# A two-layer graph network on one core: 128x512 tiles, a first pass whose triangle grows block by block, split features held in SBUF, row sums in PSUM, and an unrolled program

### What is the reference?

```python
def reference(x, adj, item_feat, W_item, b_item, W_user, b_user, W, b):   # x 10000x128, adj 10000x10000, f32
    h = maximum(layernorm(x), 0)
    x = x + relu(adj @ (item_feat @ W_item.T + b_item) + h @ W_user.T + b_user)
    h = maximum(layernorm(x), 0)
    adj1 = adj + eye(N)
    d = adj1.sum(axis=1) ** -0.5
    x = x + (d[:, None] * adj1 * d[None, :]) @ (h @ W.T + b)
    return x
```

### What does the change do?

The whole kernel is rewritten. Row blocks and chunks become 512 and 128 (19 row blocks of 512 and one of 272, 79 chunks, the last of 16 rows). A load brings a unit of two chunks, 128x1024, into one of seven buffers instead of 125x2000 into one of four. What is known of layer 2 grows by one block per row block, up to 16, so the second pass loads 216 blocks again, not 240. All layer-1 features are held split (`h_high`, `h_low`), and 16 blocks of layer 2; nothing is split afresh. 114 block pairs of layer 1 are native, all of layer 2 is split (before: 168 of layer 1 and 20 of layer 2). The native features are put into parts of `s_high` and `s_low` that are not yet taken. Row sums are added in PSUM, in 800 additions of 1024 columns instead of 400 of 2000. Layer-2 features of blocks 16 to 18 go through DRAM. The loops (`Fori`) are gone: each engine's program is written out. Features of layer 1 are all split before the first product.

```diff
-ROWS = 125
+P = 128
 CHUNKS = 4
-BLOCK = ROWS * CHUNKS
-GROUP = CHUNKS * BLOCK
-SECTION = 4
-SLOTS = 4
-PARTED = 12
-HELD = [6, 8, PARTED, PARTED, PARTED]
-FRESH = [(), (), (), (12, 13, 14, 16), (12, 13, 14, 16)]
+BLOCK = P * CHUNKS
+BLOCKS = 20
+CHUNKS_OF_ALL = 79
+UNITS = 40
+UNIT = 2 * BLOCK
+RAW = 7
+RING = 4
+HELD = 16
+NATIVES = [14, 13, 12, 11, 10, 9, 9, 8, 7, 6, 5, 4, 3, 2, 1, 0, 0, 0, 0, 0]
+NATIVE_ORDER = list(range(18, 4, -1))
...
+def known(b):
+    return min(b, HELD)
...
+def all_units():
+    out = []
+    splits = natives = 0
+    for phase in (1, 2):
+        for b in range(BLOCKS):
+            for g in column_blocks(b) if phase == 1 else range(known(b), BLOCKS):
+                split = phase == 2 or g not in native_blocks(b)
+                for u in (2 * g, 2 * g + 1):
+                    out.append(Unit(len(out), phase, b, u, split, splits if split else natives,
+                                    phase == 2 or g < known(b)))
...
-        h_high = sb("h_high", [ROWS, PARTED * CHUNKS * F], F32R)
-        h_whole = sb("h_whole", [ROWS, WHOLE * CHUNKS * F])
-        s_high = sb("s_high", [ROWS, PARTED * CHUNKS * F], F32R)
-        adj_high = [sb(f"adj_high{i}", [ROWS, HALF], F32R) for i in range(RING)]
-        adj_sb = [sb(f"adj{i}", [128, GROUP]) for i in range(SLOTS)]
-        acc = sb("acc", [128, GROUP])
+        h_high = sb("h_high", [P, CHUNKS_OF_ALL * F], F32R)
+        h_low = sb("h_low", [P, CHUNKS_OF_ALL * F], F32R)
+        s_high = sb("s_high", [P, HELD * CHUNKS * F], F32R)
+        adj_high = [sb(f"adj_high{i}", [P, UNIT], F32R) for i in range(RING)]
+        adj_sb = [sb(f"adj{i}", [P, UNIT]) for i in range(RAW)]
+        acc = bank("acc", UNIT)
...
+            def take_low(t):
+                dve.wait_ge(highs_made, t.n + 1)
+                if t.n >= RING:
+                    dve.wait_ge(lows_used, t.n - RING + 1)
+                dve.tensor_tensor(low(t), raw(t), high(t).bitcast(F32), ALU.subtract).then_inc(lows_made, 1)
...
+            def row_sum(t, k):
+                dve.wait_ge(raw_in[t.slot], landed(t.loads))
+                if k == 0:
+                    if t.b:
+                        dve.wait_ge(S["fold_made"], done(t.b - 1))
+                    dve.tensor_copy(acc[:, 0:t.cols], raw(t)).then_inc(row_sums, 1)
+                else:
+                    dve.wait_ge(row_sums, t.at)
+                    dve.tensor_tensor(acc[0:t.rows, 0:t.cols], acc[0:t.rows, 0:t.cols], raw(t), ALU.add).then_inc(
+                        row_sums, 1)
...
+            def high_products(z, features, t, first, starts):
+                w = width(t.b)
+                for i, _ in enumerate(t.parts):
+                    for k in range(2):
+                        last = pe.matmul(z[:, 0:w], chunk(features[k], first + i)[0:t.rows, :],
+                                         high(t)[:, i * w:(i + 1) * w], start=starts and i == 0 and k == 0, stop=False)
+                return last
+
+            def low_products(z, features, t, first, ends):
+                w = width(t.b)
+                for i, _ in enumerate(t.parts):
+                    last = pe.matmul(z[:, 0:w], chunk(features[0], first + i)[0:t.rows, :],
+                                     low(t)[:, i * w:(i + 1) * w], start=False,
+                                     stop=ends and i == len(t.parts) - 1)
+                return last
```

More of the change, by code:

```diff
@@ L3 @@
 from contextlib import ExitStack
+from dataclasses import dataclass
 F32 = mybir.dt.float32
@@ L39, in done, with landed @@
     return n + 1
-def stored(n):
-    return 16 * (n + 1)
-def loaded(n):
+def landed(n):
     return 16 * n
[L52 to L66, removed]
@@ L69, in halves_until, with width @@
[L69 to L101, removed]
+def width(b):
+    return BLOCK if b < LAST else REST
@@ new lines, in chunks, with spans, native_blocks, g @@
+def chunks(b):
+    return [(c, P) for c in range(CHUNKS)] if b < LAST else [(0, P), (1, P), (2, EDGE)]
+def spans(b):
+    return [(P, 0, CHUNKS * F)] if b < LAST else [(P, 0, 2 * F), (EDGE, 2 * F, 3 * F)]
+def known(b):
+    return min(b, HELD)
+def native_blocks(b):
+    return NATIVE_ORDER[:NATIVES[b]]
+@dataclass
+class Unit:
+    at: int
+    phase: int
+    b: int
+    u: int
+    split: bool
+    n: int
+    second: bool
+    @property
+    def g(self):
+        return self.u // 2
+    @property
+    def rows(self):
+        return EDGE if self.u == UNITS - 1 else P
+    @property
+    def parts(self):
+        return [CHUNKS_OF_ALL - 1] if self.u == UNITS - 1 else [2 * self.u, 2 * self.u + 1]
+    @property
+    def cols(self):
+        return len(self.parts) * width(self.b)
+    @property
+    def slot(self):
+        return (PIECES + self.at) % RAW
+    @property
+    def loads(self):
+        return (PIECES + self.at) // RAW + 1
+    @property
+    def ring(self):
+        return self.n % RING
@@ new lines, in lead, with column_blocks @@
+def lead(b, g):
+    if g in native_blocks(b):
+        return 34 - 23
+    return (54 if g < known(b) else 27) - 46
+def column_blocks(b):
+    last = [b - 1 if 1 <= b <= HELD else 0]
+    left = [g for g in range(BLOCKS) if g not in last]
+    fresh = [g for g in left if g >= known(b)]
+    first = ([g for g in fresh if g in native_blocks(b)] or fresh)[:1]
+    left = [g for g in left if g not in first]
+    share = sum(lead(b, g) for g in left) / len(left)
+    out, have = list(first), 0
+    for i in range(len(left)):
+        best = min(left, key=lambda g: (abs(have + lead(b, g) - share * (i + 1)), g))
@@ L102, in column_blocks @@
         left.remove(best)
-        lead += tensor_lead(best, section)
+        have += lead(b, best)
         out.append(best)
     return out + last
[L108 to L124, removed]
@@ L127, in natives_before @@
[L127 to L137, removed]
+def all_units():
[8 more added lines that the diff above has]
+                                    phase == 2 or g < known(b)))
+                    splits += split
+                    natives += not split
+    return out
@@ L138, in gnn_two_layers @@
+PLAN = all_units()
+FIRST_PASS = [[t for t in PLAN if t.phase == 1 and t.b == b] for b in range(BLOCKS)]
+SECOND_PASS = [[t for t in PLAN if t.phase == 2 and t.b == b] for b in range(BLOCKS)]
+SUMMED = sum(t.phase == 1 for t in PLAN)
+def gnn_two_layers(nc, x, adj_main, adj_edge, adj_rest, adj_corner, item_t, w_item_t, b_item4, w_user_t, b_user,
+                   w_out_t, b_out4, out):
     ctx = ExitStack()
@@ L276, in whole_block @@
[L276 to L285 removed]
+        whole_in = [sem(f"whole_in{i}") for i in range(len(h_tmp))]
+        raw_in = [sem(f"raw_in{i}") for i in range(RAW)]
+        highs_made = sem("highs_made")
@@ new lines, in gnn_two_layers, with chunk, whole_of, adj_of @@
+        STAGES_DMA = ("xu_in", "xr_in", "x1_stored", "part_stored", "s_stored", "s_back", "out_stored")
+        S = {n: sem(n) for n in STAGES + STAGES_DMA}
+        block = ctx.enter_context(nc.Block())
+        def chunk(features, j):
+            return features[:, j * F:(j + 1) * F]
+        def whole_of(g):
+            k = NATIVE_ORDER.index(g)
+            i = HELD - 1 - k // 2
+            return (s_high, s_low)[k % 2][:, i * CHUNKS * F:(i + 1) * CHUNKS * F].bitcast(F32)
+        def adj_of(t):
+            if t.b < LAST:
+                return adj_main[t.b, t.u] if t.rows == P else adj_edge[t.b]
+            return adj_rest[t.u] if t.rows == P else adj_corner
@@ L288, in _, with raw, high, low @@
+        def raw(t):
+            return adj_sb[t.slot][0:t.rows, 0:t.cols]
+        def high(t):
+            return adj_high[t.ring][0:t.rows, 0:t.cols]
+        def low(t):
+            return adj_low[t.ring][0:t.rows, 0:t.cols]
+        def second_at(e):
+            return (s_high, s_low, e * CHUNKS * F) if e < HELD else (h_high, h_low, (e - HELD) * CHUNKS * F)
         @block.sync
@@ L428, in apply_norm @@
+                for c, rows in chunks(k):
+                    last = act.activation(chunk(normed, c)[0:rows, :], chunk(src, c)[0:rows, :], ACT.Identity,
+                                          bias=shift[key][0:rows, c:c + 1], scale=rstd[key][0:rows, c:c + 1])
                 last.then_inc(S[signal], 1)
-            def scale_s(e, split):
-                act.wait_ge(S["sup_bias"], done(e + 1))
-                for c in range(CHUNKS):
-                    last = act.activation(normed[:, c, :], normed[:, c, :], ACT.Copy, scale=dcur[:, c:c + 1])
-                last.then_inc(S["s_scaled"], 1)
-                act.wait_ge(S["s_scaled"], done(e + 1))
-                to = s_high[:, bass.ts(e, CHUNKS * F)] if split else s_whole[:, bass.ts(e - PARTED, CHUNKS * F)]
-                act.activation(to, normed[:, :, :].rearrange("p c f -> p (c f)"), ACT.Copy).then_inc(S["s_high"], 1)
@@ L476, in pass1 @@
+                    if k == 39 and b:
                         store_x1(b - 1)
[L477 to L488 removed]
@@ new lines, in _ @@
+            for g in range(BLOCKS):
```

(201 more changed lines are left out.)

863 lines of the change are left out of this document (350 added, 513 removed).

### What does the profiler show before the change?

How to read it: one execution, slowest core, us unless ns; L and a number is a source line. 1 busy time by engine, 2 the same in 40 slices (tenths; PEclk the granted TensorE clock), 3 DMA queues, 4 the chain that set the end, 5 groups by cost and what they waited for, 6 DMA issues and landing times.

```text
span 2466.5 us, 32243 instructions
## 1 busy us (share of the span) xinstructions
PE 2423.4 (98%) x9692; PEld 1762.9 (71%) x9692; DVE 2116.9 (86%) x2151; ACT 1098.4 (45%) x1313; POOL 176.2 (7%) x149
## 2 busy tenths in 40 slices
PE   8999999999999999999999999999999999999998
PEld 5555566656766776877877877778567877787877
DVE  6999989888989898999999978879458888888887
ACT  2222233322433343444444433434236776776765
POOL 0101011100110011010010000000000000000000
PEclk9999999999999999999999999999999999999999
DMA  7888877787677677666566554655599999999997
GB/s 278 315 306 315 299 289 272 289 290 279 234 268 268 231 259 266 212 242 239 207 247 235 189 213 159 249 206 200 204 356 373 381 387 384 376 384 371 385 367 286
DMA packets 107689, 697.41 MB, mean 283 GB/s; under 512 B 12374, under 2 KB 15318, under 8 KB 107620
## 3 DMA queue, kind: packets, MB, share of 16 engines
q1 hardware_dynamic: 93456, 660.72, 73.0%
q0 software_dynamic: 6080, 20.49, 2.5%
q10 hardware_dynamic: 8084, 15.37, 1.8%
HBM read 681.16 MB, written 15.36 MB: 282 GB/s over the span
## 4 chain that ended last, share of the span: by engine, by line
PE 82%; DMA 9%; DVE 4%; issue 3%; ACT 2%; SPq 0%; DVEq 0%; ACTq 0%; POOL 0%; POOLq 0%
PE z L769 24%; PE z L780 18%; PE z L781 18%; PE z L782 18%; DMA adj<-in_adj_t 9%; DVE adj_low L629 3%; ACT adj_high L444 1%; PE ps_s L820 1%; PE z L870 1%; PE ps_r L794 1%; PE ps_d L802 1%; DMA bu<-in_b_user 1%; DVE normed L702 0%; PE ps_h L789 0%; PE ps_u L789 0%
## 5 line engine op out<-in xcount | busy, mean ns | idle before, releaser
L444 ACT ACTIVATE adj_high<-adj 125x1000 fp32r<-125x1000 f32 x912 | 919.1, 1035 | 983.7 <-DMA adj<-in_adj_t 476.3
L629 DVE TENSOR_TENSOR adj_low<-adj,adj_high 125x1000 fp32r<-125x1000 f32 x912 | 1054.7, 1195 | 166.4 <-ACT adj_high L444 157.9
L672 DVE TENSOR_TENSOR acc<-acc,adj 125x2000 f32<-125x2000 f32 x360 | 804.8, 2235 | 37.5 <-DMA adj<-in_adj_t 34.4
L780 PE MATMUL z<-adj_high,h_high 125*128 125x500 f32 x1312 | 545.7, 416 | 13.1 <-DVE adj_low L629 12.0
L782 PE MATMUL z<-adj_low,h_high 125*128 125x500 f32 x1312 | 510.3, 389 | 0.0
L781 PE MATMUL z<-adj_high,h_low 125*128 125x500 f32 x1312 | 510.2, 389 | 0.0
L769 PE MATMUL z<-adj,h_whole 125*128 125x500 f32 x1024 | 444.5, 583 | 0.0
L780 PE MATMUL z<-adj_high,s_high 125*128 125x500 f32 x960 | 375.1, 391 | 4.5 <-DVE adj_low L629 4.5
L781 PE MATMUL z<-adj_high,s_low 125*128 125x500 f32 x960 | 372.9, 388 | 0.0
L782 PE MATMUL z<-adj_low,s_high 125*128 125x500 f32 x960 | 372.8, 388 | 0.0
L769 PEld LDWEIGHTS z<-adj,h_whole 125*128 125x128 f32 x1024 | 192.2, 190 | 201.6 <-issue 197.7
(11 more groups left out here) (103 smaller groups left out, 1104.9 us busy)
## 6 DMA issues: line engine op xcount, KB each, us to landing
adj<-in_adj_t SPq DMA_DIRECT2D x640, 1000.0 KB, 6.2
x_in<-in_x POOLq DMA_DIRECT2D x40, 250.0 KB, 3.7
part_dram<-part ACTq DMA_DIRECT2D x20, 250.0 KB, 4.7
x_dram<-x ACTq DMA_DIRECT2D x20, 250.0 KB
part<-part_dram POOLq DMA_DIRECT2D x20, 250.0 KB, 6.1
x<-x_dram POOLq DMA_DIRECT2D x20, 250.0 KB, 7.1
out_dram<-normed ACTq DMA_DIRECT2D x20, 250.0 KB
adj<-in_item_t SPq DMA_DIRECT2D x4, 1000.0 KB, 7.1
```

What stands on the lines that cost most here:

```text
L444: act.activation(adj_high[ring % RING][:, :], adj_sb[p % SLOTS][0:ROWS, half * HALF:(half + 1) * HALF], ACT.Copy).then_inc(highs_made, 1)
L629: dve.tensor_tensor(adj_low[ring % RING][:, :], adj_sb[p % SLOTS][0:ROWS, half * HALF:(half + 1) * HALF], adj_high[ring % RING][:, :].bitc ...
L672: dve.tensor_tensor(acc[0:ROWS, :], acc[0:ROWS, :], adj_sb[p % SLOTS][0:ROWS, :], ALU.add).then_inc(row_sums, 1)
L780: pe.matmul(z[:, 0:BLOCK], tile(high, i, c), a_high[:, at], start=starts and c == 0, stop=False)
```

### How fast was the old version?

| | us |
|---|---|
| median of the timed runs | 2465.12 |
| lowest and highest of them | 2461.25, 2468.57 |
| span of the profiled execution | 2466.5 |
| TensorE (PE) busy | 2423.4 (98%), 9692 matmuls |
| VectorE (DVE) busy | 2116.9 (86%), 2151 instructions |
| ScalarE (ACT) busy | 1098.4 (45%) |
| from 40 to 400 us: PE, DVE busy of 360 | 356.51, 329.36 |
| from 1100 to 1450 us: PE, DVE busy of 350 | 349.88, 314.57 |
| all waits of PE for VectorE's `adj_low` | 16.5 |
| chain that ended last | PE 82%, DMA 9%, DVE 4% |

### What did the forecast say?

TensorE, busy 98%, was taken to bound the kernel, with the second pass after the change set by DMA. Start 46 + first pass 1755 + second pass 615 + tail 10 = 2426 us, range 2385 to 2485.

### Did it help?

Run time went down by 2.2%.

The changed kernel takes 2411.74 us (median of 4 runs, 2410.34 to 2413.44), the kernel before 2466.3 us (median of 4, 2461.25 to 2468.57). The ratio is 0.978, with a 95% interval of 0.9767 to 0.9794: 54.6 us faster. The prediction was 2426 us, in a range of 2385 to 2485.

The account below looks back on a forecast made before the run.

Parts of the forecast that it names:

- the first pass's products: First pass on TensorE: about 1640 us of products and 70 of transposes and small products, 1710 against 1700 before.
- The price of a split matmul: TensorE's products: split chunk of three, 0.68 us before, scaled to 512 columns as 0.695 us, for 2546 chunks.
- The second pass bound by the link: Second pass: TensorE needs 595 us, but loading 219 MB adjacency and 15 MB rest needs 611 at 383 GB/s; 615 taken.
- The stalls of the first pass: First pass: VectorE has 1695 us of work, would have to be 97% busy; 45 us of stalls added to 1710, 1755.
- Where the first pass ended before: Kernel before: start 38 us, first pass about 1738, second about 680; after, passes of 1755 and 615.
- The way to the other side: VectorE, first pass: PSUM additions or chained half-size sums cost 0.15 us more; 1815 us over 800 sums, total about 2500; slower 0.10.
- The unrolled program: Whole kernel: unrolling, like the deeper load buffers, changes little, since TensorE's waits were short; no size given.

### Why was the prediction right, and which of its terms were not?

**The cause.** The kernel got 54.6 us faster (2466.3 to 2411.7) because TensorE, which bounds it, has about 105 us less of products; 46 us of that went into lost time (70 more in the first pass over the matrix, 24 less in the second) and 4 into a longer start. The products: 3200 chunks of 125 x 500 became 3002 of 512 columns and 158 of 272, at nearly the same price per matmul, 0.226 and 0.227 us, which is about 58 us; and 296 fewer chunks are native (two f32 matmuls) and not split (three in the rounded type), 47 us by their prices. No run isolates these 47: in a kernel with the row sums added over only 64 of 1024 columns, making all native products split gave 23 us where the prices say 81, and new waits (33 us) and a lower clock (19) make up most of the difference. With the old tiles alone put back in the new kernel the time was 2479.9 us, 68 us more, 20 of them a slower start that neither kernel has and 45 in the two passes. With the coarse staircase alone put back (known features growing by four blocks at a time) it was 2450.9 us, 39 us more: the same products, but 64 us more of them in the second pass and only 30 us less time in the first. The lost time: in each of 20 row blocks VectorE stood idle for ScalarE's late copy of the row sums, 82.2 us in all, and TensorE then waited for lows, 35.4 us. With that copy put ahead of the `z` copies and nothing else changed, the kernel took 2363.9 us, 48 less. With the copy left late and VectorE freed of 712 us of row sums it took 2373.9, 38 less: the loss came of the late copy together with a VectorE that had little slack to make it up.

**The sum.** The prediction took 46 us of start, 1755 of first pass, 615 of second pass and 10 of tail, 2426. Measured: 41, 1767, 596 and 8, 2412. The direction and its reason, fewer and wider products on a TensorE that is busy 98%, were right. Three terms were mis-sized; the first pass's products came out 20 us below the forecast and its stalls 32 above, and the second pass 19 below, so that the sum is within 14 us of the measured time is in part luck.

- *The price of a split matmul.* The prediction scaled it with the columns, 0.695 us for a chunk of three at 512 columns. It is 3 x 0.227 = 0.681, hardly more than 0.679 at 500 columns. Over 2546 chunks this is 36 us less than predicted. The Trainium skill, "TensorE: Matmul & The Clock Gate", section "Back-to-back issue gap", gives columns / 2.4 + 2.5 ns for a single warm matmul. By that page, an estimate, 500 columns would take 211 ns and 512 take 216; the traces have 226 and 227, so the measured price is higher and differs less between the two. It is not fixed per matmul either: the last row block's matmuls of 272 columns start 0.125 us apart.
- *The second pass bound by the link.* The prediction held that TensorE needs 595 us and that the DMA needs 611, for 234 MB at the 383 GB/s seen before; it took 615. The pass took 596 us with TensorE busy 593, of which an estimated 582 are its products, and moved 384 GB/s x 596 us = 229 MB. At 383 GB/s those would need 598 us, so the time alone cannot tell the two bounds apart. But slices of 60 us in the same pass reach 400 and 402 GB/s, so 383 was not what the link can give, and TensorE waited only 3 us in it. A busy share of 0.99 on the DMA engines was no proof of a bound; this step of the argument failed.
- *The stalls of the first pass.* The prediction put 1695 us of work on VectorE, 97% of the pass, and added 45 us for that. VectorE was busy 1645 us, 93%, and the loss was 77 us. With the copy moved VectorE was busy 96% and the loss only 25 us, so fullness alone costs less than the 45 of the forecast; the other 52 came with the late copy. The prediction looked at busy time and did not follow, through the diff, what VectorE must wait for where one row block ends.
- *Where the first pass ended before.* The prediction set it near 1776 us; ScalarE takes the last `z1` at 1746. So it expected 17 us more in the first pass and 65 less in the second, where the traces have 57 more and 116 less. The total does not depend on it.

**The way to the other side** was that additions in PSUM, or half-size sums that wait on each other, cost VectorE 0.15 us more each. The first half does not happen: a sum of 1024 columns into PSUM and a low of the same size in SBUF both take 1.135 us from start to start, the 1.04 ns per column and some 0.07 us that the kernel before had too. The second half does, where one sum directly follows another: the next begins 1.33 us behind it, 0.20 later. But that is so for 146 of 800 sums, 29 us and not 120, since most have a low in between. The Trainium skill, "VectorE: DVE Perf Modes", in its section on the TRN2 errata, gives (columns + 151) / 0.96 ns for an f32 addition, by which, an estimate, 1024 columns take 1224 ns: the recorded duration of 1.23 us agrees, but an instruction that does not use the sum begins 0.09 us before that is over.

The unrolled program was called of little weight; in the kernel before TensorE lost only 7 us in the whole looped first pass, so the loops had little to give there. No run took the loops back in, nor the four larger load buffers.

### What carries over to other kernels?

Take prices from start to start at the very shape, and use the full 128 x 512 of a tile: a matmul of 125 x 500 cost as much here as one of 128 x 512, so odd cuts cost more than their share. When two engines are both over 90% busy, follow the stream of the second one across the seam between blocks: a copy that an idle third engine makes late, behind a copy that needs the last product, cost this kernel 48 us. Moving it gave more than freeing 712 us of the second engine's work, which gave 38. Before a saturated link is taken as a bound, look whether the consumer waits for loads.

### What did the runs show of the hardware?

- A split (rounded-type) matmul takes 0.226 us from start to start at 125 x 500 and 0.227 at 128 x 512; a native f32 one, of which a product needs two, 0.419 and 0.429.
- TensorE stood idle for 2.09 us, ran two matmuls of 512 columns and eight of one column, and soon after its granted clock read 0.55 over 3 us, with matmuls 0.425 us apart (near 1.2 GHz), and then 1.00 again. The nine matmuls from 1542.30 to 1545.93 us took 3.63 us, where nine at 0.227 take 2.04: the wait of 2 us cost 1.6 us more. After the same wait at 1751 us the clock stayed at 1.00.
- VectorE's f32 addition or subtraction of 1024 columns costs 1.135 us from start to start, with its result in PSUM or in SBUF, when the next instruction does not use the result. An addition in PSUM right behind one whose sum it uses begins 1.33 us behind it.
- One core alone was fed at up to 402 GB/s, over 60 us, in 512 KB loads; TensorE was busy 593 of the 596 us of that pass.
- Between SBUF tiles, moves of 125 rows kept TensorE waiting 14.9 us at the start, those of 128 rows 7.6.
